# Row groups weighed from the gather ring, mixed among those read back, and a one-row load in the fetch's upper half

### What does this kernel compute?

```python
def _L1_gnn_ref(x, W, att_src, att_dst, bias, rel_w, edge_index, edge_type):
    ...
    for r in range(N_REL):
        h = (x @ W[r]).reshape(N, HEADS, HEAD_DIM)
        a_s = jnp.einsum('nhc,hc->nh', h, att_src[r])
        a_d = jnp.einsum('nhc,hc->nh', h, att_dst[r])
        score = jax.nn.leaky_relu(a_s[src] + a_d[dst], NEG_SLOPE)
        ...
        alpha = ex / denom[dst]
        msg = alpha[:, :, None] * h[src]
        rel_out = jax.ops.segment_sum(msg, dst, num_segments=N).reshape(N, HEADS * HEAD_DIM)
        out = out + weights[r] * (rel_out + bias[r])
    return out

def _gat_layer(x, src, dst, W_l, a_src_l, a_dst_l, b_l, apply_act):
    ...
    alpha = e_exp / (denom[dst] + 1e-16)
    msg = h[src] * alpha[:, :, None]
    out = jax.ops.segment_sum(msg, dst, num_segments=N).reshape(N, H * F)
```

### Which lines change?

Groups gathered inside a row pass (20 before, 12 now in L1, 44 in each L3 layer) are not spilled and read back: VectorE weighs them in the ring slot, and the slot is freed by that weighing. The order in which groups are weighed no longer is that of the gathers: the late ones are put evenly among the early ones. TensorE loads its four tile numbers per group, one group ahead, where it loaded sixteen at every fourth group. In L1 the score fetch takes 66 groups instead of 56, and the two segment-total stages 14 instead of 15. The upper steps of L1's score fetch load one index row instead of two.

```diff
-L1_SPLIT = (56, 15, 3, 15, 3)
+L1_SPLIT = (66, 14, 3, 14, 3)
...
+        pass_orders = []
+        for split in (L1_SPLIT, L3_SPLIT, L3_SPLIT):
+            early, late = [*range(sum(split))], [*range(sum(split), GROUPS)]
+            mixed = [(k, (i + 1) / (len(early) + 1)) for i, k in enumerate(early)]
+            mixed += [(k, (i + 0.5) / max(len(late), 1)) for i, k in enumerate(late)]
+            pass_orders.append([k for k, _ in sorted(mixed, key=lambda pair: pair[1])])
...
# gather_background, GpSimd
-                    if slot_free[p, k]:
+                    late = sum((L1_SPLIT, L3_SPLIT, L3_SPLIT)[p])
+                    if k - DEPTH >= late:
+                        pool.wait_ge(weighed, pass_orders[p].index(k - DEPTH) + 1)
+                    elif slot_free[p, k]:
                         pool.wait_ge(spilled[j], slot_free[p, k])
...
# gather_background, SyncE
-                for k in range(first, first + count):
+                for k in range(first, first + count if weighed is None else first):
...
# score_fetch, ScalarE's queue
-                        act.dma_start(row16[:, n % 3], lo_rows[0:1, first_row:first_row + 2, n * W:(n + 1) * W].to_broadcast([P, 2, W])
+                        first, rows = (first_row, slice(0, 2)) if n < looked_up else (first_row + own_k, slice(own_k, own_k + 1))
+                        count = rows.stop - rows.start
+                        act.dma_start(row16[:, n % 3, rows], lo_rows[0:1, first:first + count, n * W:(n + 1) * W].to_broadcast([P, count, W])
...
# row_pass, VectorE
+                        if k < late:
+                            dve.wait_ge(loaded_back[r % DEPTH], back[r % DEPTH] + 16 * (r // DEPTH + 1))
+                            rows = rows_back[:, r % DEPTH, :, 0:F]
+                            r += 1
+                        else:
+                            dve.wait_ge(gathered[k % DEPTH], 16 * GB * (base + k // DEPTH + 1))
+                            rows = ring[:, k % DEPTH, :, 0:F]
+                        weighted(dve, rhs2[:, z, :, 0:F], rows, payload[:, b, 0:HEADS], HEADS)
...
# row_pass, TensorE
+                    ahead_t = tiles_of(pass_orders[p][0])
+                    for i, k in enumerate(pass_orders[p]):
+                        z, t = i % 2, ahead_t
+                        if i + 1 < GROUPS:
+                            ahead_t = tiles_of(pass_orders[p][i + 1])
+                        pe.wait_ge(ready, i + 1)
```

More of the change, by code:

```diff
@@ L167, in build @@
         scattered = [ctx.enter_context(nc.semaphore(f"scattered{z}")) for z in range(2)]
-        passes = {"gathers": 0, "stores": 0}
+        passes = {"gathers": 0, "stores": 0, "back": [0] * DEPTH}
         first_scored = LOOKED_UP * 2
@@ L174, in build @@
                 slot_free[p, k] = slot_count[k % DEPTH]
-                slot_count[k % DEPTH] += 32 if p == 0 and n >= first_scored else 16
+                if k < sum((L1_SPLIT, L3_SPLIT, L3_SPLIT)[p]):
+                    slot_count[k % DEPTH] += 32 if p == 0 and n >= first_scored else 16
                 slot_done[p, k] = slot_count[k % DEPTH]
+        pass_orders = []
[4 more added lines that the diff above has]
+            pass_orders.append([k for k, _ in sorted(mixed, key=lambda pair: pair[1])])
         def stage(*names):
@@ L646, in _, with gather_background @@
                     mm.then_inc(turned, 1)
-        def gather_background(block, table, index, first, count, store=(), terms=(), own=(), scores=None):
+        def gather_background(block, table, index, first, count, store=(), terms=(), own=(), scores=None, weighed=None):
             p, stores, w = passes["gathers"], passes["stores"], table.shape[1]
@@ L685, in _ @@
                 if scores is not None:
-                    for k in range(first + count - DEPTH, first + count):
+                    for k in range(GROUPS - first_scored - DEPTH, GROUPS - first_scored):
                         sp.wait_ge(spilled[k % DEPTH], slot_done[p, k])
@@ L903, in row_pass @@
             p, w = passes["gathers"], ahead[0].shape[1]
-            base, order, rows_back = p * (GROUPS // DEPTH), orders[p], rows_back_of(w)
+            base, order, rows_back, ring = p * (GROUPS // DEPTH), orders[p], rows_back_of(w), ring_of(w)
+            late = sum((L1_SPLIT, L3_SPLIT, L3_SPLIT)[p])
+            back = passes["back"]
+            reload = [(i, k) for i, k in enumerate(pass_orders[p]) if k < late]
             row_sums = psf[:, 0:T * F].rearrange("p (t f) -> p t f", f=F)
@@ L906, in row_pass @@
             with st:
-                gather_background(block, *ahead)
+                gather_background(block, *ahead, weighed=ready)
                 @block.scalar
                 def _(act):
[L911 to L917, removed]
+                    for r, (i, k) in enumerate(reload):
+                        if r >= DEPTH:
+                            act.wait_ge(ready, reload[r - DEPTH][0] + 1)
+                        act.wait_ge(spilled[k % DEPTH], slot_done[p, k])
+                        act.dma_start(rows_back[:, r % DEPTH].rearrange("p u f -> p (u f)"), row_spill[order[k]][:, 0:GB * w]
+                                      ).then_inc(loaded_back[r % DEPTH], 16)
@@ L919, in _ @@
                 @block.vector
                 def _(dve):
[L921 to L924, removed]
+                    r = 0
+                    for i, k in enumerate(pass_orders[p]):
+                        n = order[k]
+                        z, b = i % 2, slice(n * GB, (n + 1) * GB)
+                        if i >= 2:
+                            dve.wait_ge(used, i - 1)
@@ L925, in _ @@
                         dve.tensor_tensor(onehot2[:, z], bc(iota_free[:, :], [P, GB, P], 1),
                                           bc(lo["D"][:, b], [P, GB, P], 2), ALU.is_equal)
-                        dve.wait_ge(loaded_back[j], 16 * (m + 1))
-                        weighted(dve, rhs2[:, z, :, 0:F], rows_back[:, j, :, 0:F], payload[:, b, 0:HEADS], HEADS)
+                        if k < late:
[5 more added lines that the diff above has]
+                            rows = ring[:, k % DEPTH, :, 0:F]
@@ L936, in _, with tiles_of @@
                         pe.matmul(ps[:, k, :], zeros[:, 0:P], zeros[:, :], start=True, stop=False)
[L937 to L941, removed]
+                    def tiles_of(k):
+                        b = order[k] * GB
+                        _, regs = nc.values_load_multi_w_load_instructions(
+                            tid["D"][0:1, b:b + GB], engines=(mybir.EngineType.PE,), min_val=0, max_val=T - 1,
+                            skip_runtime_bounds_check_because="bases() clamps the tiles to 0..T-1")
+                        return regs
+                    ahead_t = tiles_of(pass_orders[p][0])
+                    for i, k in enumerate(pass_orders[p]):
+                        z, t = i % 2, ahead_t
+                        if i + 1 < GROUPS:
+                            ahead_t = tiles_of(pass_orders[p][i + 1])
+                        pe.wait_ge(ready, i + 1)
                         for u in range(GB):
-                            at, m = t[n % NG * GB + u], onehot2[:, z, u, :]
+                            at, m = t[u], onehot2[:, z, u, :]
                             mm = pe.matmul(row_sums[:, ds(at, 1), :], m, rhs2[:, z, u, 0:F], start=False, stop=False,
@@ L950, in row_pass @@
             passes["gathers"] += 1
+            passes["back"] = [back[j] + 16 * len(reload[j::DEPTH]) for j in range(DEPTH)]
         def dense(sources, n, dest, bias=None, add=False, further=None):
```

### What does the profiler show before the change?

How to read it: one execution, slowest core, us unless ns; L and a number is a source line. 1 busy time by engine, 2 the same in 40 slices (tenths; PEclk the granted TensorE clock), 3 DMA queues, 4 the chain that set the end, 5 groups by cost and what they waited for, 6 DMA issues and landing times. The chain is left out here.

```text
span 5470.0 us, 61840 instructions
## 1 busy us (share of the span) xinstructions
PE 3060.8 (56%) x19554; PEld 2060.3 (38%) x19554; DVE 3017.3 (55%) x3744; ACT 1195.8 (22%) x1160; POOL 1933.9 (35%) x1826
## 2 busy tenths in 40 slices
PE   1044336999987959858397305535546446364362
PEld 1033322444444524534285204422236335264251
DVE  5822225777763241242443687769956676366673
ACT  2421110111135222122131010034435300153000
POOL 0077770000000000000176477600027677377774
PEclk9955557999999979979686557867765577555685
DMA  0000001000047234122478337511138556486474
GB/s 19 0 2 2 2 2 47 31 31 31 31 151 236 82 112 144 48 79 74 89 177 174 88 92 218 173 43 56 53 80 223 145 169 206 95 222 173 135 225 95
DMA packets 343054, 553.95 MB, mean 101 GB/s; under 512 B 96442, under 2 KB 168436, under 8 KB 342132
## 3 DMA queue, kind: packets, MB, share of 16 engines
q1 hardware_dynamic: 148740, 257.25, 14.0%
q10 hardware_dynamic: 136144, 203.10, 13.4%
q0 software_dynamic: 57920, 90.27, 8.5%
HBM read 402.45 MB, written 147.52 MB: 101 GB/s over the span
## 5 line engine op out<-in xcount | busy, mean ns | idle before, releaser
L666 POOL DMA_INDIRECT arena<-row_table,idx_Dsrc x896 | 937.4, 1046 | 943.1 <-DMA row_table<-arena 623.5
L666 POOL DMA_INDIRECT arena<-rel_h_table,idx_DsrcT x448 | 515.8, 1151 | 2068.5 <-DMA rel_h_table<-node_a 1830.6
L1281 PE MATMUL ps<-arena 128*128 128x512 bf16 (+1 forms) x3136 | 639.8, 364 | 68.5 <-ACTq L1296 57.2
L944 PE MATMUL ps<-rhsf,onehot 128*128 128x128 f32 x2688 | 424.3, 309 | 262.7 <-DVEq L929 255.7
L536 POOL DMA_INDIRECT edges_by_dst<-recst,posidx x416 | 421.7, 1014 | 402.2 <-DVEq L481 271.6
L1253 DVE TENSOR_SCALAR arena<-arena,src_of 128x3200 bf16<-128x3200 int16 x448 | 441.4, 1049 | 196.6 <-PE ps L1281 193.1
L802 PE MATMUL ps<-arena 128*128 128x100 bf16 x4704 | 371.0, 266 | 237.7 <-DVEq L834 226.9
L944 PEld LDWEIGHTS ps<-rhsf,onehot 128*128 128x128 f32 x2688 | 364.1, 211 | 325.0 <-issue 322.9
L1437 PE MATMUL ps<-arena 128*128 128x512 f32 (+1 forms) x1050 | 410.4, 554 | 74.9 <-ACTq L1426 70.1
L1281 PEld LDWEIGHTS ps<-arena 128*128 128x128 bf16 x3136 | 287.7, 99 | 420.8 <-ACTq L1296 82.2
L802 PEld LDWEIGHTS ps<-arena 128*128 128x128 bf16 x4704 | 343.9, 132 | 248.6 <-DVEq L834 236.9
(11 more groups left out here) (314 smaller groups left out, 4932.7 us busy)
## 6 DMA issues: line engine op xcount, KB each, us to landing
arena<-lo_rows ACTq DMA_DIRECT2D x168, 512.0 KB
arena<-turned_counts SPq DMA_DIRECT2D x100, 800.0 KB, 4.4
row_spill<-arena SPq DMA_DIRECT2D x224, 256.0 KB
arena<-row_spill ACTq DMA_DIRECT2D x224, 256.0 KB, 3.9
arena<-running_counts SPq DMA_DIRECT2D x50, 800.0 KB, 6.6
row_spill<-arena SPq DMA_DIRECT2D x112, 264.0 KB
arena<-row_spill ACTq DMA_DIRECT2D x112, 264.0 KB, 4.9
running_counts<-arena SPq DMA_DIRECT2D x25, 800.0 KB
```

The costliest lines, as they stand in the source:

```text
L666: pool.indirect_dma_start(ring[:, j, u, :], None, table, bass.IndirectOffsetOnAxis(index[:, b:b + 1], 0)).then_inc(gathered[j], 16)
L944: mm = pe.matmul(row_sums[:, ds(at, 1), :], m, rhs2[:, z, u, 0:F], start=False, stop=False, skip_group_check=True)
L1281: mm = pe.matmul(psf[:, a:a + n], dst_hot[:, z, :], src_hot[:, z, a:a + n], start=False, stop=True, skip_group_check=True)
```

### How long did it take before?

| what | value |
|---|---|
| time, median of 3 runs (lowest to highest) | 5471.98 us (5470.73 to 5476.45) |
| profiled execution, its time | 5471.72 us |
| profiled execution, its span | 5470.0 us |
| busy: TensorE, VectorE, ScalarE, GpSimd | 3060.8, 3017.3, 1195.8, 1933.9 us |
| line 666, L1 gathers, 448 | 515.8 us busy, mean 1151 ns |
| line 666, L3 gathers, 896 | 937.4 us busy, mean 1046 ns |
| DMA, mean over the span | 101 GB/s |
| mean granted clock, share of full | 0.735 |

### What was expected?

Each row pass has its own limit: GpSimd's node terms in L1, its gathers and the tail after them in L3. Gains of 18, 20, 10 and 6 us sum to 54, less 7: 5425 us, 8 in 10 between 5385 and 5463.

### What happened to the run time?

The edit saved 0.97% of the run time.

The changed kernel takes 5423.11 us (median of six, 5406.24 to 5428.60), against 5471.35 us in the same runs for the kernel before; the ratio is 0.9903, 95% interval 0.9886 to 0.9921. The profiled execution has a span of 5421.9 us, 48.1 us less than before.

What follows compares the result with a forecast made beforehand.

Steps and rivals of the forecast that it cites:

- L1's pass ends by GpSimd's node terms: L1's row pass: GpSimd's last node terms hold the stage open; 32 fewer gathers remove VectorE's idle time, 18 us.
- Ten more groups fit into the score fetch: L1's score fetch: the ten moved groups fit after its last gather, where GpSimd idles for 79 us.
- Ten us off each L3 pass: End of both L3 passes: without spill and read back of the last group, and with less traffic, 20 us together.
- The saved traffic brings no more: L3 passes: the gathers, about 240 us a pass, stay, so less traffic gains nothing beyond the 10 us each.
- Ten us for the fetch: L1's upper score fetch: half the bytes shorten VectorE's 37.5 us wait for index rows; 10 us gained.
- Six us for the two segment-total stages: Segment-total stages: each loses four gathers of about 1.9 us while VectorE is 96% busy; 3 us each.
- Seven us given back in the passes: Taken off the gains: VectorE waiting in order for a late row and for own rows loaded earlier, 7 us.
- TensorE losing the high clock: L3 passes, strongest way to a slower kernel: clock at 0.50, 289 us a pass against 250, about 5516 us.

### Why was the prediction right?

The kernel went from 5471.35 to 5423.11 us, and 5425 us had been forecast. The main cause: GpSimd's queue of indirect gathers, and what follows its last gather, set the ends of the row passes. In L1 the change took 32 gathers off the queue whose end held the stage open; in L3 it cut what follows the last gather. Together that is 43 of 48 us (19.9, 7.3 and 15.8).

- L1's pass ends by GpSimd's node terms, so VectorE's idle 18 us goes: right. It fell from 18.05 to 0.30 us. With the old split alone put back it was 16.82 us again and the kernel took 5441.88 us. The ring weighing has next to no part in it: with every late group still spilled, weighed in the order of the gathers and with TensorE's old tile loads, the pass took 172.6 us, against 171.1 us in the changed kernel and 191.0 us before.
- Ten more groups fit into the score fetch: right. Their last gather's instruction ends 16.5 us before the fetch does. With one index row loaded the fetch takes 360.1 us without them and 360.9 to 363.1 us with them, in three kernels; with both rows loaded they cost more, 373.7 against 368.2 us.
- Ten us off each L3 pass, as spill and read back of the last group drop out: right in cause and, on average, in size. From the end of the last gather's instruction to the copy of the sums the time fell from 22.7 and 23.0 us to 13.1 and 11.8 us. The passes themselves fell by 7.3 and 15.8 us, as the gathers took 2.2 us more in one and 4.6 us less in the other. Two kernels with the spill give 264.5 to 267.1 us a pass, three with the ring weighing in the mixed order 251.3 to 257.2 us; the means, 265.4 and 254.2 us, are 11 us apart. With the ring weighing but all late groups weighed last, what follows the last gather was short as well, 14.8 and 15.9 us. TensorE's tile loads were changed in no run alone.
- "The saved traffic brings no more": right. DMA's busy share over the first L3 pass fell from 0.75 to 0.49, and GpSimd still took 244.0 us from the first mask to its last gather (241.8 before). With the late groups weighed last, they were not spilled either, and a pass took 305 us.
- Ten us for the fetch: mis-sized, 7.3 us. VectorE's wait for index rows fell only from 37.5 to 31.3 us; with both rows it was 49.1 us. The ten groups explain little of it, as without them the fetch was 8.1 us shorter than before. What is left of the wait falls where the packets of some gathers take 1.4 us each instead of 0.3 us; whether they cause it was not tried.
- Six us for the two segment-total stages: mis-sized, 2.8 us. Four gathers fewer are about 7.7 us a stage at 1.92 us each, but VectorE is itself up to 96% busy in these stages; the stretch was 270.3 and 270.2 us with fifteen groups in each, and 267.4 to 267.6 us with fourteen, in four kernels.
- Seven us given back in the passes for waits in order and earlier loads of own rows: not found. L1's masks to its copy of the sums took 167.3 us after 169.4. What offset the gains was elsewhere: the fetch began 4.1 us later, over code that the change doesn't touch, and the stretch between the L3 passes took 2.2 us more. The fetch's start lies between 2699.7 and 2708.8 us in the six kernels traced.
- So the nearness of 5423 to 5425 is partly luck. The gains forecast at 18, 20, 10 and 6 us came out at 19.9, 23.1, 7.3 and 2.8 us, where misses of both signs cancel, and about as much as had been taken back was lost for another reason.
- TensorE losing the high clock, at 289 us a pass: it did not happen, and that price was misread. The granted clock averaged 0.80 to 0.86 in the evenly mixed passes. The 10 us with 31 matmuls, from which the 289 us were worked out, begin 1.1 us before the pass, and seven of the 31 only clear the sums. The 24 that belong to groups took 5.22 us at 0.50, which is 1.74 us for a group of eight. An estimate from that is 195 us for 112 groups, less than the 240 us of the gathers. The 250 us put beside it are too few as well: from the first to the last matmul of a group the passes before took 259 and 262 us. TensorE, busy 32 to 34 of 50 us, was not the limit: 179 to 191 matmuls in 50 us are 2.1 to 2.2 us a group, the pace at which GpSimd's gathers let the mixed order run.

### What carries over to other kernels?

Find which queue's end holds a stage open, and move instances from that queue to a stage where its engine idles; here 32 gathers moved were worth 20 us, while DMA's busy share, cut from 0.75 to 0.49 in an L3 pass, brought its last gather no earlier. A consumer that reads from a gather ring instead of a copy shortens the tail after the last gather, but it also holds the slots, so it has to take them at the pace at which they are filled: with all late groups weighed after the early ones GpSimd stood still for 55 us in an L3 pass, and the kernel took 5591.05 us in one run, against 5423.11 us. Before work is moved into a stage, free what that stage shares with it; ten groups cost the fetch 1 to 3 us with the halved loads and 5.5 us without.

### What did the runs show of the hardware?

The line of a gather on GpSimd ends long before its data is there. In the changed kernel VectorE waited for rows of gathers whose instructions had ended, and the last group of the last pass was weighed 8.2 us after the last one's end, right behind VectorE's wait of 1.26 us for its data. The Trainium skill, page "Perfetto Trace Analysis", section "DMA Instruction — SWDGE (GPSIMD)", says that the end shown there is that of descriptor generation and not of the data movement; the trace agrees.

Packets of some gathers were far slower than the others, at the end of each L3 pass among them. These are the gathers' DMA queue in the changed kernel from 4600 to 4650 us and then from 4650 to 4682 us (packets, MB, share of 16 engines' time):

```profile
q0 software_dynamic: 1104, 2.30, 24.9%
```

```profile
q0 software_dynamic: 496, 0.98, 69.5%
```

About half of these packets are of 4 bytes and took 0.01 us. The others, of 4096 bytes, took 0.35 us on average in the first window (560 of them, half under 0.22 us) and 1.47 us in the second (240), while the queue that reads back was idle in the second. These packets fall into what is left of the tail, where VectorE waits for rows.

The slow packets go with the last five groups of the edge list and not with the end of a pass. L1's fetch gathers these groups as its 52nd to 56th, and there the packets of gathers 209 to 224 (of 4224 bytes) took 1.39 us on average; those of the last 32 gathers of rows for L1's pass took 0.19 us. The list's filler slots may be why, as they lie at its end and name one and the same row; that was not tried.

TensorE's clock did not settle at one level in the evenly spread passes. With the late groups weighed last, 50 us of an L3 pass show 1.00 with 283 dense matmuls and 0.50 with 80 at the gathers' pace; in the mixed order the mean of windows with 32 to 34 us of matmuls in 50 is 0.80 to 0.86, as the granted clock goes back and forth between the two.
